# Two feed-forward stages around an attention stage: later row loads for the second stretch, and one earlier power on GpSimd

### Which function is being tuned?

```python
x = x + 0.5 * ffn(layernorm(x), ...)        # x: (4, 1024, 256) float32
x = x + attn(layernorm(x), ...)             # conv, SSD scan, gate, layernorm, out projection
x = x + 0.5 * ffn(layernorm(x), ...)        # same weights as the first

def ffn(x):                                 # 4096 tokens, 16 experts, 4 of them per token
    tidx, tw = route(x, router_weight, e_bias)
    g = einsum('th,eih->tei', x, gate_w); u = einsum('th,eih->tei', x, up_w)
    yo = einsum('tei,ehi->teh', silu(g) * u, down_w)
    return einsum('te,teh->th', combine(tidx, tw), yo) + shared_mlp(x)
```

### What does the change do?

In both feed-forward stages, a load of a quad of the second stretch or later now stands no earlier than behind store `stored_by(16)` of y. By the slots that is store 8 in the first stage and store 12 in the second, where quad 8 stood behind store 2 before. Quads 8 to 10 (first stage) and 8 to 12 (second) move; later ones stay. On GpSimd one `next(other)` moves from after the second group's twelfth block to after its ninth.

```diff
+    def stored_by(self, n):
+        return max(m for m in range(n) if self.of_pair(m) + DOWN_ROUTED < self.of_pair(n) - AHEAD - 1)
...
+        second = routed_before(1) // 2
+        load_behind = [max(2 * (q - XQ - early), SLOTS.stored_by(2 * second) if q >= second else 0)
+                       for q in range(pairs // 2)]
         for n in range(pairs):
             store_y(n)
-            if n % 2 == 0 and XQ + early + n // 2 < pairs // 2:
-                load_quad(XQ + early + n // 2)
+            for q in range(XQ + early, pairs // 2):
+                if load_behind[q] == n:
+                    load_quad(q)
...
-                if g == NG - 1 and b in (2, 3, 4):
+                if g == 1 and b == 8 or g == NG - 1 and b in (2, 3, 4):
                     next(other, None)
...
         gather_group(0)
         gather_group(1)
-        next(other, None)
         gather_group(2)
```

### Where does the old version spend its time?

One profiled execution on the slowest core, in us unless ns is written; L12 is line 12 of the kernel. 1 busy time (PEld: TensorE's weight loads), 2 busy tenths in 40 slices (PEclk: granted clock), 3 DMA queues, 4 the chain that ended last, 5 costly groups with the idle time before them and its releaser, 6 DMA issues.

```text
span 1457.4 us, 23386 instructions
## 1 busy us (share of the span) xinstructions
PE 1277.4 (88%) x6904; PEld 1099.9 (75%) x6904; DVE 893.9 (61%) x2190; ACT 626.1 (43%) x1088; POOL 973.7 (67%) x1340
## 2 busy tenths in 40 slices
PE   5697999999967699999999999896988399999990
PEld 5595888888855578888888887785877388888880
DVE  5765722354628997877878887767657322354553
ACT  2153344434414456566566565561342134444320
POOL 3588880584848597887978879531757870384876
PEclk9898999999988899999999999997989799999995
DMA  9974585687743201000000000204434364587753
GB/s 357 406 275 170 167 305 180 211 286 228 243 163 131 91 2 44 16 30 16 30 30 29 29 0 30 81 30 168 177 132 170 134 239 167 196 277 237 234 172 113
DMA packets 86919, 218.43 MB, mean 150 GB/s; under 512 B 16272, under 2 KB 28560, under 8 KB 85904
## 3 DMA queue, kind: packets, MB, share of 16 engines
q1 hardware_dynamic: 62224, 149.82, 28.9%
q0 software_dynamic: 24576, 67.14, 14.6%
HBM read 109.43 MB, written 107.48 MB: 149 GB/s over the span
## 4 chain that ended last, share of the span: by engine, by line
PE 47%; DVE 18%; POOL 16%; issue 13%; DMA 3%; ACT 3%; POOLq 0%; DVEq 0%; another core or an unknown queue 0%; SPq 0%; ACTq 0%
POOL f_gbuf L493 10%; PE ps L1082 8%; PE ps L1116 7%; PE ps L1087 6%; DVE at_xs L1854 4%; PE ps L1050 4%; PE ps L2054 4%; PE ps L2056 3%; PE ps L2055 3%; PE ps L2115 3%; POOL xg L467 2%; PE ps L1066 2%; PE ps L2116 1%; DMA f_gbuf<-yg,f_rows 1%; DVE f_xin L843 1%
## 5 line engine op out<-in xcount | busy, mean ns | idle before, releaser
L493 POOL DMA_INDIRECT f_gbuf<-yg,f_rows x256 | 270.2, 1055 | 214.0 <-DMA yg<-f_yo 160.0
L467 POOL DMA_INDIRECT xg<-f_xn,f_rows x256 | 251.8, 984 | 113.5 <-DVE f_rows L770 59.6
L1082 PE MATMUL ps<-f_wgu,f_xT 128*128 x1248 | 297.4, 381 | 3.0 <-DVE f_hT L823 3.0
L1082 PEld LDWEIGHTS ps<-f_wgu,f_xT 128*128 128x128 f32 x1248 | 226.4, 191 | 27.9 <-issue 3.2
L819 DVE TENSOR_TENSOR f_h<-ps,f_sg 128x256 f32<-128x256 f32 x156 | 65.9, 422 | 240.1 <-ACT f_sg L547 239.4
L1116 PE MATMUL ps<-f_wd,f_hT 128*128 x624 | 163.9, 386 | 39.1 <-ACT f_yo L556 20.9
L547 ACT ACTIVATE f_sg<-ps 128x256 f32<-128x256 f32 x156 | 59.8, 383 | 314.2 <-PE ps L1082 314.2
L843 DVE SCALAR_TENSOR_TENSOR f_xin<-f_gbuf,f_w,f_xin 128x256 f32<-128x256 f32 x256 | 126.6, 495 | 83.7 <-DMA f_gbuf<-yg,f_rows 76.8
L1116 PEld LDWEIGHTS ps<-f_wd,f_hT 128*128 128x128 f32 x624 | 118.0, 192 | 61.0 <-issue 45.5
L1087 PE MATMUL ps<-f_xT,f_wgu_sh 128*128 128x256 f32 x512 | 132.5, 413 | 24.2 <-DVE f_hT L823 24.2
L1854 DVE SCALAR_TENSOR_TENSOR at_xs<-at_raw,at_taps,at_xs 128x512 f32<-128x512 f32 x136 | 140.8, 1038 | 8.1 <-POOL at_xs L1505 4.0
(11 more groups left out here) (258 smaller groups left out, 2704.8 us busy)
## 6 DMA issues: line engine op xcount, KB each, us to landing
f_xq<-xg SPq DMA_DIRECT2D x78, 512.0 KB, 4.3
yg<-f_yo SPq DMA_DIRECT2D x156, 256.0 KB
xg<-f_gbuf SPq DMA_DIRECT2D x39, 512.0 KB, 6.4
f_wgu<-in_gate_up SPq DMA_DIRECT2D x4, 1280.0 KB, 15.8
f_xin<-in_x SPq DMA_DIRECT2D x8, 512.0 KB, 7.1
xg<-f_xn,f_rows POOLq DMA_INDIRECT x256
f_gbuf<-yg,f_rows POOLq DMA_INDIRECT x256
x<-f_xin SPq DMA_DIRECT2D x8, 512.0 KB, 4.1
```

What stands on the lines that cost most here:

```text
L467: G.indirect_dma_start(xg[0:USED[g] * P, :], bass.IndirectOffsetOnAxis(ap=rows[g][:, b, k:k + 1], axis=0), xn[:, SUB * TILE0[g] + b, :], N ...
L493: G.indirect_dma_start(gbuf[:, n % GBUF, k, :], None, yg[0:USED[g] * P, :], bass.IndirectOffsetOnAxis(ap=rows[g][:, b, k:k + 1], axis=0), ...
L1082: last = T.matmul(gu_ps[:, j % 2, s * 2 * P:(s + 1) * 2 * P], x_of(k, s, d), weight(wgu[:, :, d, :], experts[s]), start=(d == 0), stop=(d ...
```

### How fast was the old version?

| what | value |
|---|---|
| time, median of 3 (lowest to highest) | 1460.06 us (1457.27 to 1461.88) |
| profiled execution: time / span | 1459.14 us / 1457.4 us |
| busy: PE, DVE, ACT, POOL | 88%, 61%, 43%, 67% of the span |
| granted TensorE clock, mean of the span | 0.948 of full speed |
| fetch of one row set (L493), scatter of one (L467), mean | 1055 ns, 984 ns |
| PE busy in 1140 to 1165 us, granted clock there | 4.48 us of 25, 0.67 |
| PE busy in 1180 to 1255 us, granted clock there | 75.00 us of 75, 1.00 |

### What was expected?

PE was taken to bound both places except where made to wait. The sum was 1460 - 22 (second stage) - 9 (power) + 1 (first stage) = 1430 us, 8 times in 10 between 1423 and 1441.

### Faster or slower?

Change in run time: -1.7%.

The kernel takes 1434.6 us (median of eight runs, 1432.96 to 1438.58) where the kernel before took 1460.04 beside it: a ratio of 0.983, 95% interval 0.9818 to 0.9842, that is 25.4 us less. The profiled execution took 1440.19 us, longer than any of the eight, and part of that lies ahead of every changed instruction; its rows are read for where time went, the medians for how much.

The account below looks back on a forecast made before the run.

Parts of the forecast that it names:

- The second stage: Second feed-forward stage: loads behind store 12 let PE work through its 20.88 us stop; 20.9 + 2 - 1, about 22 us saved.
- The wait that would be left for the first rows of the second stretch: Second feed-forward stage: PE still waits some 1 us for quad 8 once the long stop is gone.
- when TensorE first needs these rows: Second feed-forward stage: turning of pair 16, placed at about 1186 us; with the stop filled, PE gets there near 1164 us.
- The landing: Second feed-forward stage: scatters land at about 1160 us whatever SP does, and a load lands in about 4.3 us.
- The half-clock time of about 2 us after the stop: Second feed-forward stage: first matmuls after the stop run at half clock (2.07 us against 1.03); some 2 us saved without it.
- The early power: First stage's end: power behind the ninth block comes about 15.7 us earlier, saving 9 us of PE's 10.18 us wait.
- VectorE to wait for the last fetched blocks in its stead: First stage's end: the last three blocks' fetches come some 1.7 us later, and VectorE waits for these instead.
- The first stage's loads: First feed-forward stage: PE hardly waits there, so the moved loads give nothing and may cost a microsecond.
- The other side: Both stages: late quad 8 keeps PE waiting as long, early power stalls fetches; about 1466 us, slower given 0.02.

### Why the prediction came out as it did

**Main cause.** The gain comes chiefly from one stop of TensorE in the second feed-forward stage. The transfer queue works in order, and its first load of the second stretch stood behind the third store of y. It waited there 33.8 us for the second group's scatters. The stores behind it held the four y buffers full, so TensorE stood 20.9 us with work left that needed no new rows. With the load behind the thirteenth store that stop is gone. With the loads of both stages moved and the power left, the kernel took 1445.9 us against 1460.35; with those of the first stage alone 1462.74; so, by subtraction, the second stage's loads bring about 17 us of the 25.4. Letting only four more stores through left a stop of 11.3 us and a time of 1452.15: the stop follows the stores that are held, not the rows that are missing.

The Trainium skill ("DMA: Bandwidth & Descriptors", section "Anatomy of one DMA — SWDGE (gpsimd) path") says, in a section on GpSimd's transfers, that the DMA engines do not wait on semaphores and that any such wait happens at the engine that issues the transfer, before it is dispatched. The traces agree for the queue of plain transfers too: it stood 33.8 us ahead of one load, and the stores behind it went out only afterwards.

**The second stage, forecast at 22 us, measured at about 17.** The mechanism was right; two terms of the sum were mis-sized.
- The wait that would be left for the first rows of the second stretch was put at 1 us; it is 3.5 us after the change and 3.0 us with the loads of both stages moved and the power left. The step that failed is when TensorE first needs these rows. The prediction said about 1164 us on the time scale of the trace before, because it placed the transposing of these rows at 1186 us there; the trace has it at 1183.54. After the change TensorE is ready for them at 1158.31, and the work just ahead runs 2.65 us earlier than before, so that is 1160.96 on the old scale: 3 us sooner than forecast. The landing was forecast well. The load took 5.3 us in place of 4.3 but went out 0.9 us sooner than forecast, and was done at 1161.74, or 1164.4 on the old scale against 1160 + 4.3. It went out about as soon as the scatters were there: the group's last scatter started at 1153.91, and the same scatter took 2.42 us to land in the trace before, which gives an estimate of 1156.33 against the load's 1156.47.
- The half-clock time of about 2 us after the stop was counted as saved. The shorter wait still has it: after 3.47 us of waiting eight matmuls took 3.62 us in place of 1.89 and the next four 1.75 in place of 1.03. With those two and the transposing itself (1.12 in place of 0.60) it cost 3.0 us, 1.1 more than the 1.9 after the long stop.

Together, 20.9 less 3.5 and less 1.1 gives 16.3. The two traces show the same: TensorE was 2.65 us earlier just ahead of the stop and 18.89 us earlier behind it, a gain of 16.2, and 19.1 us earlier at the end, so the gain reaches the end as forecast. The times give 16.9 by subtraction.

**The early power, forecast at 9 us, measured at 8.8.** With it moved alone the kernel took 1451.58 us against 1460.35, with an interval of 4.8 to 10.8 us for the gain, so the close agreement is partly luck. VectorE had waited 11.8 us and TensorE 10.2 us for one small power that stood behind three blocks of fetches though its input was ready 33.4 us before it began. The prediction expected VectorE to wait for the last fetched blocks in its stead, and it does (2.27, 3.56 and 1.02 us with the power moved alone). The next step, the load of the attention's weights, comes 10.3 us earlier; a slower load (7.93 us against 6.97) and slower first matmuls (6.34 us against 5.11) take 2.2 of that back, so 8.1 us are left at the attention's first matmul. The prediction had neither this load nor these losses; it took 9 of TensorE's 10.18 us without following the path to the next step.

**The first stage's loads, forecast at nothing to 1 us lost, cost 2.4.** TensorE had not stood there, so there was no stop to remove, and with these loads moved alone the first of them lands 1.91 us late. The rows it loads were there at 182.17 us in the trace before; behind its store the load goes out only at 191.11. The interval of the loss, 0.1 to 3.9 us, does not exclude the forecast.

**The other side** was that the late burst of loads would make TensorE wait as long as before. Part of it is there, 3.0 to 3.5 us in the second stage and 1.6 to 1.9 in the first, but it is not near the 20.9 us that went. The two parts run alone bring 14.5 and 8.8 us, 23.3 together against 25.4; the difference lies within their intervals (12.7 to 19.4 us and 4.8 to 10.8 us), and no more is read into it.

### What carries over to other kernels?

A queue that issues in order makes everything behind a waiting load wait as well: let the stores that are ready go out ahead of it, but only until what it waits for is there. In the second stage the new place met that moment to about 0.1 us, by the estimate above, so an earlier place would hardly have brought the rows sooner; none was run. In the first stage it was some 8 us too late, and a load that could have been there came 1.9 us after TensorE was ready. Where there was no stop, the same move only makes the load late. A one-microsecond instruction on an engine that works in order, as the power here, should stand where its input becomes ready, not behind a train of issues; what the move is worth is then read from the next thing that its consumers wait for.

### What did the runs show that was not expected?

What a wait cost in clock did not follow its length. At the second stage's stop, 20.88 us without work cost 1.9 us of matmuls at half speed in the trace before, and 20.03 us cost 2.8 with the power moved alone. The wait of 11.29 us, with four more stores let through, cost 2.5, and that of 3.47 us after the change cost 3.0. At the first stage's end 6.95 us cost 1.5 in the trace before and 10.00 us cost 2.9 after the change. Each is one execution. After the 1.91 us wait with the first stage's loads moved alone the next transposing took 0.66 us against 0.60, at a granted clock of 1.00, so the clock had hardly moved.

The same instructions can also meet the clock differently from one execution to the next. Ahead of anything changed, 16 matmuls took 3.70 us from 67.23 us in one trace and 5.37 from 68.48 us in the other, at a granted clock between 66 and 75 us of 0.97 and 0.67, and the work was 2.9 us late from there on. The Trainium skill ("TensorE: Matmul & The Clock Gate", "Part 1: The HAM clock gate") says that the moment at which full speed comes back varies from run to run, and gives half a microsecond either way for back-to-back matmuls. These two rows agree that it varies; here it came at least 1.2 us later in the second trace, where full speed is back only within the group that starts at 68.48.
